# Flow attention's second pass: the q load moved ahead of K and V and given its own wait, two sets of tiles swapped, two more scatter turns beside it

## The diff under test

In the second pass the load of q stands first and waits for the dots of the turn two before (`f_dot`), where all three loads waited for the V^T K products of that turn (`f_kv`). Turn t uses buffer 1 - t % 2 of Q, K and V where it used t % 2, and turn 0 is loaded first, in the buffers that the first pass leaves first. GpSimd issues 22 scatter turns of 17 in this stage where it issued 20, and the stage after it 17 turns of 4 where it issued 17 of 6.

```diff
-        SCAT_A, SCAT_B, SCAT_C = 2, 18, 20
-        SCAT_E, SCAT_LAST = 6, 17
+        SCAT_A, SCAT_B, SCAT_C = 2, 18, 22
+        SCAT_E, SCAT_LAST = 4, 17
...
-        wo_raw = K[turns7 % 2]
+        wo_raw = K[1 - turns7 % 2]
...
                 def load_mix(t, s):
+                    b = 1 - s
+                    e.wait_ge(f_dot.sem, f_dot.freed(t))
+                    e.dma_start(Q[b][:, :, :], turn_rows_of(q_d, t)).then_inc(q_in3.sems[s], 16)
                     e.wait_ge(f_kv.sem, f_kv.freed(t))
-                    e.dma_start(K[s][:, :, :], turn_rows_of(k_d, t)).then_inc(k_in3.sems[s], 16)
-                    e.dma_start(Q[s][:, :, :], turn_rows_of(q_d, t)).then_inc(q_in3.sems[s], 16)
-                    e.dma_start(V[s][:, :, :], turn_rows_of(v_d, t)).then_inc(v_in3.sems[s], 16)
+                    e.dma_start(K[b][:, :, :], turn_rows_of(k_d, t)).then_inc(k_in3.sems[s], 16)
+                    e.dma_start(V[b][:, :, :], turn_rows_of(v_d, t)).then_inc(v_in3.sems[s], 16)
 
                 e.wait_ge(f_use.sem, f_use.after(turns7 - 2))
-                load_mix(1, 1)
+                load_mix(0, 0)
                 e.wait_ge(f_use.sem, f_use.after(turns7 - 1))
                 e.wait_ge(s_bsum_f, 1)
                 e.wait_ge(s_scaled_f, C)
                 e.wait_ge(s_router_lo, 1)
-                load_mix(0, 0)
+                load_mix(1, 1)
                 stages(e, turns7, (0, load_mix), first=2)
...
-                            mm = e.matmul(PKV[:, c, :], V[s][0:rows, g, c * P:(c + 1) * P],
-                                          K[s][0:rows, g, c * P:(c + 1) * P], start=False, stop=False,
+                            mm = e.matmul(PKV[:, c, :], V[1 - s][0:rows, g, c * P:(c + 1) * P],
+                                          K[1 - s][0:rows, g, c * P:(c + 1) * P], start=False, stop=False,
...
-                def dot(t, s, ins, f, row_of_q, row_of_k, between):
+                def dot(t, s, b, ins, f, row_of_q, row_of_k, between):
...
-                    dot(t, s, (q_in3, k_in3), f_dot, PK, PQ, between)
+                    dot(t, s, 1 - s, (q_in3, k_in3), f_dot, PK, PQ, between)
...
-                    e.tensor_tensor(heads(V[s]), heads(V[s]), wide(ex[s][:, :, H:2 * H]), ALU.mult)\
+                    e.tensor_tensor(heads(V[1 - s]), heads(V[1 - s]), wide(ex[s][:, :, H:2 * H]), ALU.mult)\
```

More of the change, by code:

```diff
@@ L1125, in tile_self @@
                     self_rows(u - 1, 1 - b, SELF2 if second else SELF1)
-                def dot(t, s, ins, f, row_of_q, row_of_k, between):
+                def dot(t, s, b, ins, f, row_of_q, row_of_k, between):
                     e.wait_ge(f.sem, f.after(t - 1))
-                    for i, (b, row) in enumerate(((Q, row_of_q), (K, row_of_k))):
+                    for i, (rows, row) in enumerate(((Q, row_of_q), (K, row_of_k))):
                         e.wait_ge(ins[i].sems[s], ins[i].after(t, s))
@@ L1134, in dot @@
                             e.wait_ge(f.sem, f.after(t, 2))
-                        e.scalar_tensor_tensor(out=QA[:, :, :], in0=b[s][:, :, :], scalar=EPS_FLOW,
+                        e.scalar_tensor_tensor(out=QA[:, :, :], in0=rows[b][:, :, :], scalar=EPS_FLOW,
                                                in1=row[:, :].unsqueeze(1).broadcast_to([P, G7, D]),
@@ L1148, in sums @@
                 def sums(t, s, between):
-                    dot(t, s, (q_in, k_in), f_sum, PK, PQ, between)
+                    dot(t, s, s, (q_in, k_in), f_sum, PK, PQ, between)
                     e.wait_ge(f_use.sem, f_use.freed(t))
```

## What the kernel has to compute

```python
conserved_sink = einsum('nhld,nhd->nhl', q + EPS, (k * source_outgoing[..., None]).sum(axis=2) + EPS)
conserved_source = einsum('nhld,nhd->nhl', k + EPS, (q * sink_incoming[..., None]).sum(axis=2) + EPS)
conserved_source = clip(conserved_source, -1.0, 1.0)
sink_allocation = sigmoid(conserved_sink * (float(L) / float(S)))
source_competition = softmax(conserved_source, axis=-1) * float(S)
kv = einsum('nhld,nhlm->nhdm', k, v * source_competition[..., None])
```

## The kernel as it stood

| | |
|---|---|
| median time | 3130.19 us |
| the profiled execution: its time | 3137.83 us |
| its span | 3136.1 us |
| busy PE, DVE, ACT, POOL | 2721.5, 2201.8, 738.7, 1984.5 us |
| granted TensorE clock, mean | 0.929 of 2.4 GHz |
| `L212 POOL DMA_INDIRECT rec_d<-rec,to`, the scatters | 782, busy 784.6 us, 229.8 us idle before them |
| `L1135 DVE QA<-Qc,PK` in the second pass | 7, 3886 ns each, 43.3 us idle before them, for `DMA Qc<-q_d` |
| q load in the second pass, issue to landing | 17.7 us median |
| k load, v load there | 10.4 us, 23.6 us |

### Its profile

One profiled execution on the slowest core, in us unless ns is written; L12 is line 12 of the kernel. 1 busy time (PEld: TensorE's weight loads), 2 busy tenths in 40 slices (PEclk: granted clock), 3 DMA queues, 4 the chain that ended last, 5 costly groups with the idle time before them and its releaser, 6 DMA issues. The chain is left out here.

```text
span 3136.1 us, 43962 instructions
## 1 busy us (share of the span) xinstructions
PE 2721.5 (87%) x11446; PEld 1859.5 (59%) x11447; DVE 2201.8 (70%) x3541; ACT 738.7 (24%) x1253; POOL 1984.5 (63%) x2387
## 2 busy tenths in 40 slices
PE   3859999979978896959999999999998797899898
PEld 1427888855547785724444444444444695687787
DVE  9944555556756654848888888888887789566566
ACT  1003333311111113701111111111111452333333
POOL 0057777757777715767777777777776430565665
PEclk9979999989988898989999999999999556899999
DMA  3314444455656645657778777777778873676564
GB/s 108 112 32 154 152 152 154 151 181 171 213 202 222 222 171 198 192 172 242 243 240 246 238 244 236 241 239 238 240 237 194 249 256 105 220 267 219 184 204 151
DMA packets 284506, 618.95 MB, mean 197 GB/s; under 512 B 58226, under 2 KB 63355, under 8 KB 284434
## 3 DMA queue, kind: packets, MB, share of 16 engines
q0 software_dynamic: 120416, 316.67, 33.9%
q1 hardware_dynamic: 134448, 249.22, 23.4%
q10 hardware_dynamic: 29570, 52.20, 4.8%
HBM read 462.17 MB, written 161.39 MB: 199 GB/s over the span
## 5 line engine op out<-in xcount | busy, mean ns | idle before, releaser
L1657 POOL DMA_INDIRECT gathered<-y_d,table x834 | 795.2, 954 | 270.5 <-issue 172.9
L212 POOL DMA_INDIRECT rec_d<-rec,to x782 | 784.6, 1003 | 229.8 <-issue 226.7
L1668 PE MATMUL PA<-gathered,onehot 128*128 128x512 f32 x1668 | 757.3, 596 | 36.8 <-DMA gathered<-y_d,table 33.5
L1760 DVE TENSOR_TENSOR agg<-agg,PA 128x512 f32 x834 | 570.0, 683 | 206.6 <-PE PA L1668 130.5
L1668 PEld LDWEIGHTS PA<-gathered,onehot 128*128 128x128 f32 x1668 | 305.6, 190 | 351.9 <-issue 278.9
L2498 DVE TENSOR_TENSOR ZLm<-PTZm,ZHm 128x512 fp32r<-128x512 f32 x112 | 77.4, 691 | 144.0 <-ACT ZHm L2472 144.0
L206 POOL COPY to<-place_i 128x17 int32 (+3 forms) x57 | 12.3, 216 | 262.0 <-DVE place_i L607 171.8
L2387 POOL DMA_INDIRECT ZX<-zx_d,from_m x112 | 120.4, 1075 | 29.5 <-issue 21.9
L2427 PE MATMUL PHm<-e_hi,ZHm 128*128 x448 | 136.4, 304 | 3.1 <-DVE ZLm L2498 2.7
L1745 DVE TENSOR_TENSOR onehot<-PC,row_f 128x768 f32<-128x768 f32 x139 | 131.7, 947 | 0.0
L2427 PE MATMUL PHm<-e_hi,ZLm 128*128 x448 | 126.3, 282 | 0.0
(11 more groups left out here) (468 smaller groups left out, 6658.5 us busy)
## 6 DMA issues: line engine op xcount, KB each, us to landing
Qc<-q_d SPq DMA_DIRECT2D x14, 1792.0 KB, 17.0
Kc<-k_d SPq DMA_DIRECT2D x14, 1792.0 KB, 14.7
gathered<-y_d,table POOLq DMA_INDIRECT x834, 4.1
xn_d<-XN SPq DMA_DIRECT2D x49, 256.0 KB
q_d<-Q SPq DMA_DIRECT2D x49, 256.0 KB, 2.0
k_d<-K SPq DMA_DIRECT2D x49, 256.0 KB
v_d<-V SPq DMA_DIRECT2D x49, 256.0 KB, 2.1
XNc<-xn_d ACTq DMA_DIRECT2D x49, 256.0 KB, 5.8
```

Of the source, the lines that this page charges most:

```text
L212: e.indirect_dma_start(dest, bass.IndirectOffsetOnAxis(to[s][0:rows, j:j + 1], 0), rec[s][0:rows, 2 * j:2 * j + 2], None).then_inc(scat.se ...
L1657: e.indirect_dma_start(gathered[t % 2][j][:, :], None, y_d, bass.IndirectOffsetOnAxis(table[:, GRP * t + j, 0:1], 0))\
L1668: e.matmul(PA[j][:, :], onehot[s][:, j, :], gathered[s][j][:, :], start=True, stop=True)\
L1760: e.tensor_tensor(rows, rows, PA[j][:, :], ALU.add).then_inc(f_add.sem, 1)
```

## On the chip

Faster: a run takes 1.4% less time than it did.

The changed kernel takes 3089.03 us (four runs, 3087.69 to 3090.73), the kernel before 3130.2 us (four runs, one more than in the table before, 3129.01 to 3137.28): 0.9864 times before, 95% interval 0.985 to 0.9878. Its profiled execution took 3088.92 us, with a span of 3087.2 us.

A forecast was written before the change was run, and what follows sets the result against it. It took VectorE, waiting 41.0 us for q, to set the pace in attention's second half. 3130 - 37 (attention, capped by GpSimd) - 4 (next stage) = 3089 us, 8 times in 10 between 3079 and 3106.

The forecast's parts named there:

- The turn of 30 to 31 us: Attention's second half: a turn without the wait for q needs 30.9 us on VectorE and 29.9 us on TensorE.
- the 36 to 42 foreseen: End of attention's tiles: nearly all of the 41 us of waiting for q should go, 36 to 42 us.
- Lets q(t) go about a turn earlier, and takes it out of the burst that k and v must cross: Second pass: q loads once the dots of t-2 are done, apart from k and v, so nearly all waiting goes.
- A cap just where the tiles end, 37 us: End of attention: GpSimd, with two more scatter turns, ends about 41 us before the old end; gain taken as 37 us.
- About 4 us in the stage after: Stage after attention: with 34 scatter issues fewer, the tiles and their last store end it, about 4 us sooner.

## Review

### Why the prediction was right, and where two of its terms were not

**The main cause.** VectorE waited for q, because q was issued behind k. In the second pass five turns waited 41.0 us in all. With q issued ahead of k and nothing else changed, the kernel took 3095.14 us against 3133.36 on the same chip, 38.2 us less (35 by the ratio of the runs); with all the edits to the loads and the scatters as before it took 3092.83, 40.5 less. The prediction calls the products that free the buffer those of the previous turn; by the code they are those of the turn two before, which changes none of its numbers. Whichever load comes first lands 10.4 us after its issue and the second after 17.7. VectorE wants q first and k two passes later (8.9 us with the small work between), so k can take the second place at almost no cost: 0.57 us once.

**The turn of 30 to 31 us.** Right. I took VectorE's turn without its wait, 30.9 us, and TensorE's sum of products, 29.9 us; measured are 30.2 us. The 30.9 came from the longest turn; over four turns VectorE had 38.0 us with 8.1 of wait in them, 29.9 without. TensorE sets this pace now: it is busy 207.98 of 215.7 us in the pass. Nearly the whole wait came back, since TensorE's work of a turn takes no longer than VectorE's did without its wait. The tiles' end moved 43.4 us between the traces (VectorE's last operation, 1197.70 to 1154.31), a little over the 36 to 42 foreseen.

**"Lets q(t) go about a turn earlier, and takes it out of the burst that k and v must cross."** The first half came true, the second only in part, and most of the gain needed neither. The timeline of the changed kernel, VectorE, TensorE and SyncE:

```profile
946.70 6.41 PE L1010 MATMUL PKV<-Kc,Vc 128*128 128x128 f32 x56
951.91 0.19 DVE L1204 TENSOR_SCALAR dots<-dots 128x56 f32<-128x56 f32 x1
953.14 0.38 SPq L906 DMA_DIRECT2D Kc<-k_d  x1
953.66 0.48 SPq L907 DMA_DIRECT2D Vc<-v_d  x1
954.77 3.91 SPq L904 DMA_DIRECT2D Qc<-q_d  x1
...
983.16 0.37 SPq L906 DMA_DIRECT2D Kc<-k_d  x1
```

The q of turn 3 goes out at 954.77, 28.4 us ahead of its own k at 983.16. But the dots of turn 1 that it waits for end at 952.10, only 1.0 us before the products of turn 0 end (953.11) and let k and v of turn 2 go. SyncE issues in program order, so q(3) stands behind these two, 2.7 us after its own condition was met. It has left its own burst and joined the one before as the third load; only turn 2's q, at 929.00, goes out alone. Landings, KB and median us, in the window 945 to 985:

```profile
Kc<-k_d SPq DMA_DIRECT2D x2, 1792.0 KB, 10.9
Vc<-v_d SPq DMA_DIRECT2D x2, 1792.0 KB, 19.5
Qc<-q_d SPq DMA_DIRECT2D x2, 1792.0 KB, 24.9
```

So this q lands near 980, some 15 us before VectorE starts on it at 995.03: the early wait buys slack, not a free path. The three land in the order of issue. The Trainium skill ("DMA: Bandwidth & Descriptors", section "Two DMAs through the same engine are not ordered") says that within one queue of a DMA engine descriptors start in order, without a promise about the order in which their writes end; these landings fit that, and no run here shows a later load that lands first. The early wait and the swapped tiles together are worth the 2.3 us between 3095.14 and 3092.83; in the traces attention ends 2.1 us later with the reorder alone (1156.56 against 1154.45), where VectorE still waits 2.94 and 1.63 us for q. The two intervals of the times overlap, so that size is not certain. Which of the two edits carries it was not run apart, but turn 0 starts at 912.64 without the swap and at 912.88 with it, so the swap did nothing for turn 0.

**"A cap just where the tiles end, 37 us."** The cap was rightly seen, its price not. I had GpSimd done 41 us before the old end and took 37, which leaves about 4 us of handover. GpSimd's end was right: in the trace its last scatter ends at 1157.10, 41.9 us before 1199.01. But the wait for the scatters has passed by 1158.3, and yet the drains that end the stage come only at 1164.3 and the next stage's first instruction starts at 1165.10. Where VectorE is last, the next stage starts 1.04 us after it (1197.70 to 1198.74). So the handover took 8.27 us, and attention's end moved 33.6 us between the traces, not 37; with the loads alone it moved 44.6. With 21 scatter turns instead of 22 GpSimd ends neither stage, attention ends 9.7 us sooner and the kernel takes 3078.9 us.

**"About 4 us in the stage after."** Mis-sized: this stage went from 156.0 to 141.6 us, 14.4. The tiles' part was right (the last store left at 1337.67 before, the last scatter was done at 1344.33), but the same handover came on top, 10.67 us from there to the next stage, against 3.3 us from the last store where the tiles end it (1303.65 to 1306.92). With the scatters moved alone the kernel gained 8.1 us by the ratio and 10.6 by the medians, less than the 13.8 by which this stage shrank in their trace; where the rest went stays open. On top of the loads they gain only 3 to 5 (spans of 3090.5 and 3087.2 us, ratios of 0.9879 and 0.9864, whose intervals overlap), as they give 10.9 back at attention's end.

**Why the sum came out right.** My terms were 37 + 4 = 41, the traces' are 33.6 + 14.4 = 48, and the medians' difference is 41.2. The two errors, 3.4 too much and 10.4 too little, leave 7 us, and they don't show in the time because the traced execution of before is 7.6 us over its median. That 3089 met a measured 3089.03 to the microsecond is luck: the terms weren't that good.

### What to carry to other kernels

When an engine waits for one of several loads that go out together, put the one it uses first ahead; here that single line gave 38 of the 40.5 us that all edits to the loads gave. The finer condition for it added little, because after the reorder only 4.6 us of waiting for q were left. Before giving a load an earlier condition, look when that condition is met and what stands ahead of the load in its queue: here it was met 1 us before the two older loads could go, and q went behind them. When work is moved to fill an engine's idle tail, don't fill it to the end: leave room for the handover that follows GpSimd's last indirect DMA, 8 to 11 us here. Size the terms of a sum apart and hold each to its own stage, since a right total can come of two wrong ones.

### What the runs showed of the hardware that I had not expected

A stage that ends on GpSimd's indirect DMAs ends late: 8.27 us from the last one's end to the next stage in attention, the same in two traces, and 10.67 to 10.68 in the stage after in four, while such a DMA lands in 2.1 us in the median. For about 6 us of it, from 1158.3 to 1164.3, no engine has an instruction and the DMA queues are all but still. The end of GpSimd's wait for the scatters, the drain with which SyncE ends the stage, and the window between them:

```profile
L226 POOLq EVENT_SEMAPHORE  x1: 17/17/17, 1158.3 to 1158.3; - x1
```

```profile
L142 SPq DRAIN  x1: 7/7/7, 1164.3 to 1164.3; - x1
```

```profile
1158.30:1164.30 6.00, 0.00 (x0) 0.00 (x0) 0.00 (x0) 0.00 (x0) 0.00 (x0) 0.50 0.00 0
```

What GpSimd does there was not settled, nor why it takes 8 us in one stage and 10.7 in the other; with 21 scatter turns, where it is done 19 and 16 us before the next stage, it costs nothing.

Three loads of 1.8 MB that SyncE issues together, with the tiles' traffic beside them, land one after another in the order of issue, whichever tensor comes first. In medians of five it takes from issue to landing 10.4, 17.7 and 23.6 us with k, q, v, and 10.4, 17.7 and 25.3 with q, k, v.

The second pass of before isn't the same length in every execution: 212.3 and 212.8 us from turn 0 to turn 6 in its own two traces, 207.3 with the scatters moved alone, with nearly the same waits for q. The reason stays open.
